# Edge counts from rows of 256 edges, with two ranges of source nodes in one column

### Which function is being tuned?

```python
def layernorm(x): m, v = x.mean(-1), x.var(-1); return (x - m) / sqrt(v + 1e-5)

def L0(x):                                   # mean over the incoming edges
    sums = segment_sum(x[src], dst, 625); counts = segment_sum(1, dst, 625)
    return sums / max(counts, 1) @ W_l.T + x @ W_r.T + b_r

def L1(x):                                   # attention over the edges and a loop at each node
    h = (x @ W).reshape(n, 4, 64)
    e = leaky_relu((h * att_src).sum(-1)[src] + (h * att_dst).sum(-1)[dst], 0.2)
    alpha = softmax of e over the edges into one node
    return relu(layernorm(segment_sum(h[src] * alpha, dst, 625) + bias + x) * gamma + beta)

def L2(x):                                   # a small network on every edge
    feat = concatenate([x[dst], x[src] - x[dst]])
    msg = relu(feat @ W1 + b1) @ W2 + b2
    return segment_sum(msg, dst, 625) / (deg + 1e-8)

def L3(x):                                   # scores and values of the first 625 edges
    ...

x = layernorm(x + L0(x)); x = layernorm(x + L1(x)); x = layernorm(x + L2(x)); x = layernorm(x + L3(x))
```

### Which lines change?

Rows have 256 edges, so there are 79 of them and at most 83 entries, with room for 84 (14 groups of six). Each entry holds two items, the even and the odd edges of its row, so that the list has room for 168 items, and layer L2 goes over 168 (28 turns). A node of sources below 375 is marked 1 in its column of 375, one from 375 on is marked 2048 in column `src - 375`, so that one matmul of 375 columns replaces the two of an item; the two ranges are separated when `adj` is copied out. The source one-hot compares with a column number and multiplies by a weight, both read per partition. The targets of the even items come from one VectorE instruction for six of them, those of the odd items from ScalarE. The loop is written out as 14 groups without a branch, each with six tile numbers loaded. A test made of two more loads of `dst` (one edge on, 2048 edges on) decides whether this form or a plain one, in a hardware loop, is run: it is this form when the edges are sorted and no two equal targets are 2048 edges apart. The last product of the linear part moves into the loop.

```diff
-ET = 128
+ET = 256
 TILES = -(-E // ET)
 TAIL = E - (TILES - 1) * ET
-LOW_TILES = TILES - 128
 U = 6
 TOGETHER = 4
 HALF = U // 2
 GROUP = 6
 GROUPS = 3
-WIDE = GROUP * GROUPS
-DVE_HOTS = 2
-FAST_WIDE = -(-(TILES + NT - 1) // WIDE)
-FAST_ITEMS = FAST_WIDE * WIDE
+FAST_GROUPS = -(-(TILES + NT - 1) // GROUP)
+FAST_TWOS = FAST_GROUPS * GROUP
+FAST_ITEMS = 2 * FAST_TWOS
 FAST_TURNS = FAST_ITEMS // U
-ALL_WIDE = -(-(TILES * NT) // WIDE)
-ALL_ITEMS = ALL_WIDE * WIDE
+ALL_GROUPS = -(-(TILES * NT) // GROUP)
+ALL_TWOS = ALL_GROUPS * GROUP
+ALL_ITEMS = 2 * ALL_TWOS
 ALL_TURNS = ALL_ITEMS // U
-REST_CHUNK = (ALL_ITEMS - FAST_ITEMS) // 2
+REST_CHUNK = (ALL_TWOS - FAST_TWOS) // 2
...
+LOWER = 3 * NP
+UPPER = 2 * NP
+HEAVY = 2048
+FAR = 8
+ROUND = float(1 << 23)
 SPLIT = 256
+MOST = ALL_TWOS * (2 * E + 1)
...
+        c3 = c2 + GROUPS * GROUP * 2 * LOWER
+        hot_src = halves[:, c2:c3].rearrange("p (j k r s) -> p j k r s", j=GROUPS, k=GROUP, r=2)
+        plain_src = halves[:, c2:c2 + GROUP * 2 * NW].rearrange("p (k r s) -> p k r s", k=GROUP, r=2)
+        c4 = c3 + GROUPS * 2 * GROUP * 128
+        hot_dst = halves[:, c3:c4].rearrange("p (j r k s) -> p j r k s", j=GROUPS, r=2, k=GROUP)
...
+        def two_item(turn, k, r):
+
+            return bass.ds(2 * GROUP * turn + (2 * k + r - 2 * GROUP), 1)
+
+        def twos(ap, r):
+
+            return ap.rearrange("p (i r) -> p i r", r=2)[:, :, r]
...
+            load_edges(dst_i, dst, 0, True, dst_loaded)
+            load_edges(src_i, src, 0, False, src_loaded)
+            load_edges(dst_next, dst, 1, False, shifted_loaded)
+            load_edges(dst_far, dst, FAR * ET, False, shifted_loaded)
...
+            def hots(g, j, before, aparts):
+                if before is not None:
+                    act.wait_ge(hots_used[j], before)
+                for k in range(GROUP):
+                    last = nc.scalar.activation(apart[:, j, k, :], iota16[:, 0:128], ACT.Abs, bias=t_dst[:, two_item(g, k, 1)],
+                                                scale=-1.0)
+                last.then_inc(apart_done, 1)
+                act.wait_ge(apart_done, aparts)
+                nc.scalar.activation(hot_dst[:, j, 1, :, :], apart[:, j, :, :], ACT.Relu, bias=ones[:, 0:1],
                                      scale=-1.0).then_inc(dst_built[j], 1)
 
-            act.wait_ge(list_read, 1)
-            n = act.value_load(count[0:1, 0:1], min_val=0, max_val=ALL_ITEMS)
-            hots(1, first=True)
-            linear_out(NT - 2)
+            act.wait_ge(list_read, 2)
+            n = act.value_load(count[0:1, 0:1], min_val=0, max_val=MOST)
+            with act.If(n <= FAST_TWOS):
+                for g in range(1, FAST_GROUPS + 1):
+                    use, j = divmod(g - 1, GROUPS)
+                    hots(g, j, use or None, g)
+                    if g < 3:
+                        linear_out(NT - 3 + g)
...
+            with act.If(n <= FAST_TWOS):
+                act.wait_ge(adj_done, 1)
+                for b in range(NT):
+                    nc.scalar.activation(adj[0:NP, b, LOWER:N], ps[0:NP, b, 0:UPPER], ACT.Relu, bias=below[0:NP, :],
+                                         scale=1.0 / HEAVY).then_inc(adj_copied_a, 1)
+                    copy(adj[0:NP, b, 0:LOWER], ps[0:NP, b, 0:LOWER]).then_inc(adj_copied_a, 1)
...
+            dve.wait_ge(shifted_loaded, 96)
+            step(V.tensor_tensor(against[:, 0:ET], dst_f[:, :], dst_next, ALU.is_gt))
+            step(V.tensor_tensor(against[:, ET:2 * ET], dst_f[:, :], dst_far, ALU.is_equal))
+            settle()
+            step(V.tensor_reduce(odd[:, :], against[:, :], AX.X, ALU.add))
+            settle()
+            V.scalar_tensor_tensor(entries[:, :], odd[:, :], float(ALL_TWOS), has_sum[:, NT - 1:NT], ALU.mult,
+                                   ALU.add).then_inc(entries_ready, 1)
...
+                two = slice(2 * lo, 2 * (lo + w))
+                for r in range(2):
+                    V.tensor_copy(twos(t_src[:, two], r), ps[:, r, 0:w])
+                    V.tensor_scalar(twos(t_dst[:, two], r), ps[:, 2 + r, 0:w], 1.0, None, ALU.subtract)
+                    V.tensor_copy(twos(t_tile[0:1, PAD + 2 * lo:PAD + 2 * (lo + w)], r), ps[0:1, 5, 0:w]).then_inc(done, 1)
...
+            def hots(g, j, before):
+                if before is not None:
+                    dve.wait_ge(hots_used[j], before)
+                column = slice(GROUP * (g - 1), GROUP * g)
+                V.tensor_tensor(hot_dst[:, j, 0, :, :], iota16[:, 0:128].unsqueeze(1).to_broadcast([128, GROUP, 128]),
+                                t_dst16[:, column].unsqueeze(2).to_broadcast([128, GROUP, 128]), ALU.is_equal)
+                for k in range(GROUP):
+                    for r in range(2):
+                        at = two_item(g, k, r)
+                        last = V.tensor_scalar(hot_src[:, j, k, r, :], iota16[:, 0:LOWER], t_column[:, at], t_weight[:, at],
+                                               ALU.is_equal, ALU.mult)
+                last.then_inc(src_built[j], 1)
...
+            with dve.If(n <= FAST_TWOS):
+                for g in range(1, FAST_GROUPS + 1):
+                    use, j = divmod(g - 1, GROUPS)
+                    hots(g, j, use or None)
+                for b in range(NT):
+                    upper, lower = adj[0:NP, b, LOWER:N], adj[0:NP, b, 0:UPPER]
+                    dve.wait_ge(adj_copied_a, 2 * b + 1)
+                    step(V.tensor_scalar(upper, upper, ROUND, ROUND, ALU.add, ALU.subtract))
+                    dve.wait_ge(adj_copied_a, 2 * b + 2)
+                    settle()
+                    V.scalar_tensor_tensor(lower, upper, -float(HEAVY), lower, ALU.mult, ALU.add).then_inc(adj_copied_v, 1)
...
-            hots(1, first=True)
-            with dve.Fori(2, FAST_WIDE + 1) as g:
-                hots(g)
...
-                tiles = tiles_at(WIDE * g + (PAD - WIDE), WIDE)
-                for j in range(GROUPS):
-                    pe.wait_ge(src_built[j], g)
-                    pe.wait_ge(dst_built[j], g)
-                    for k in range(GROUP * j, GROUP * (j + 1)):
-                        mm(ps[:, bass.ds(tiles[k], 1), :], hot_dst[:, k, :], hot_src[:, k, 0:512], False, True)
-                        last = mm(flat[:, bass.ds(tiles[k] * 128 + 2560, 128)], hot_dst[:, k, :], hot_src[:, k, 512:NW],
-                                  False, True)
...
+            def last_linear():
+                pe.wait_ge(lin_read, 4)
+                linear(NT - 1)
+
+            with pe.If(n_items <= FAST_TWOS):
+                pe.wait_ge(lin_read, 2)
+                for b in range(NT):
+                    mm(ps[:, b, 0:LOWER], zeros[:, 0:128], zeros[:, 0:LOWER], True, True)
+                for g in range(1, FAST_GROUPS + 1):
+                    use, j = divmod(g - 1, GROUPS)
+                    group = PAD + 2 * GROUP * (g - 1)
+                    _, tiles = nc.values_load_multi_w_load_instructions(
+                        twos(t_tile[0:1, group:group + 2 * GROUP], 0), engines=[mybir.EngineType.PE], min_val=0, max_val=NT - 1,
+                        skip_runtime_bounds_check_because="a node tile's number: one of 0 to NT - 1, or 0 where no item is")
+                    pe.wait_ge(src_built[j], use + 1)
+                    pe.wait_ge(dst_built[j], use + 1)
+                    for k in range(GROUP):
+                        tile = tiles[k]
+                        for r in range(2):
+                            last = mm(ps[:, bass.ds(tile, 1), 0:LOWER], hot_dst[:, j, r, k, :], hot_src[:, j, k, r, :],
+                                      False, True)
                     last.then_inc(hots_used[j], 1)
-
-            with pe.Fori(1, FAST_WIDE + 1) as g:
-                adjacency(g)
-            with pe.If(n_items > FAST_ITEMS):
-                with pe.Fori(FAST_WIDE + 1, ALL_WIDE + 1) as g:
-                    adjacency(g)
-            mm(ps[:, 6, :], zeros[:, 0:128], zeros[:, :], False, True).then_inc(adj_done, 1)
-            pe.wait_ge(lin_read, 2 * NT - 2)
-            linear(NT - 1)
-
-            pe.wait_ge(adj_copied_v, 3)
-            pe.wait_ge(adj_copied_a, 3)
-            for n in range(NT * NT):
-                s, d = n // NT, n % NT
-                last = nc.tensor.transpose(ps[0:NP, n // 4, (n % 4) * NP:(n % 4 + 1) * NP], adj[0:NP, d, s * NP:(s + 1) * NP],
-                                           ident[0:NP, 0:NP])
-                if n % 4 == 3 or n == NT * NT - 1:
-                    last.then_inc(adjT_done, 1)
+                    if g == 2:
+                        last_linear()
+                mm(ps[:, 4, 0:LOWER], zeros[:, 0:128], zeros[:, 0:LOWER], False, True).then_inc(adj_done, 1)
```

More of the change, by code:

```diff
@@ L88, in program @@
         b1_row = sb("b1_row", [128, HID], f32)
[L90 to L99, removed]
+        src_i = sb("src_i", [128, ET], i32)
+        dst_i = sb("dst_i", [128, ET], i32)
+        src16 = sb("src16", [128, ET], f16)
+        dst_f = sb("dst_f", [128, ET], f32)
```

(190 more changed lines are left out.)

132 lines of the change are left out of this document (61 added, 71 removed).

### What did one profiled run look like?

How to read it: one execution, slowest core, us unless ns; L and a number is a source line. 1 busy time by engine, 2 the same in 40 slices (tenths; PEclk the granted TensorE clock), 3 DMA queues, 4 the chain that set the end, 5 groups by cost and what they waited for, 6 DMA issues and landing times.

```text
span 586.9 us, 8979 instructions
## 1 busy us (share of the span) xinstructions
PE 448.8 (76%) x2119; PEld 316.8 (54%) x2120; DVE 390.9 (67%) x992; ACT 287.0 (49%) x754; POOL 232.3 (40%) x221
## 2 busy tenths in 40 slices
PE   4986667899587769787979868879878888897840
PEld 2533334578333324466757656767666666675640
DVE  3486688376799792666867756767766777673525
ACT  1185677315846503454646645556545555561410
POOL 4500000101756400455665644555645555536040
PEclk9988899899766978898998978899988989888985
DMA  7500000000000002455564544455544545530001
GB/s 170 164 1 0 0 0 1 1 1 0 2 0 1 2 0 71 130 143 159 160 172 136 162 135 132 140 165 142 164 140 131 166 142 160 152 107 5 0 3 44
DMA packets 20439, 49.91 MB, mean 85 GB/s; under 512 B 4403, under 2 KB 8653, under 8 KB 20414
## 3 DMA queue, kind: packets, MB, share of 16 engines
q0 software_dynamic: 13120, 42.49, 25.6%
q1 hardware_dynamic: 6120, 5.95, 3.6%
q10 hardware_dynamic: 1174, 1.16, 0.7%
HBM read 47.66 MB, written 1.93 MB: 84 GB/s over the span
## 4 chain that ended last, share of the span: by engine, by line
PE 62%; DVE 12%; issue 11%; ACT 6%; another core or an unknown queue 3%; DMA 3%; POOL 1%; ACTq 0%; DVEq 0%
PE ps L973 57%; DVE q_sb L798 3%; PE ps L1187 2%; DMA w_lr<-in_L_gnn_W_r 2%; ACT arena L438 2%; DVE x L779 2%; DVE arena L882 1%; ACT arena L448 1%; DVE stats L723 1%; POOL al_g L390 1%; ACT xT L403 1%; PE ps L987 1%; ACT arena L403 1%; PE ps L1251 1%
## 5 line engine op out<-in xcount | busy, mean ns | idle before, releaser
L361 POOL DMA_INDIRECT arena<-q_table,gidx x162 | 160.0, 988 | 164.8 <-issue 49.7
L882 DVE TENSOR_TENSOR arena<-arena,ps 128x512 f32<-128x512 f32 x162 | 110.9, 684 | 58.8 <-PE ps L973 39.1
L973 PE MATMUL ps<-parts,hotT 125*128 x324 | 116.1, 442 | 31.3 <-issue 15.7
L973 PE MATMUL ps<-whole,hot 128*128 128x256 f32 x324 | 113.5, 434 | 17.0 <-issue 17.0
L973 PE MATMUL ps<-rounded,hot 128*128 128x256 f32 x324 | 100.5, 393 | 0.2 <-DVE rounded L888 0.2
L403 ACT ACTIVATE hotT<-ps 125x128 fp32r<-125x128 f32 x162 | 44.7, 276 | 98.4 <-PE ps L1187 58.4
L553 ACT ACTIVATE whole<-arena 128x256 f32<-128x256 f32 x162 | 67.6, 417 | 28.2 <-DVE arena L882 18.5
L973 PEld LDWEIGHTS ps<-parts,hotT 125*128 125x128 f32 x324 | 56.0, 206 | 40.6 <-issue 39.9
L973 PE MATMUL ps<-arena 128*128 128x512 f16 (+1 forms) x334 | 56.7, 329 | 23.8 <-issue 21.2
L888 DVE SCALAR_TENSOR_TENSOR rounded<-arena,rounded 128x256 fp32r<-128x256 f32 x162 | 68.7, 424 | 8.8 <-issue 5.0
L973 PEld LDWEIGHTS ps<-rounded,hot 128*128 128x128 f32 x324 | 65.6, 205 | 13.2 <-issue 3.0
(11 more groups left out here) (182 smaller groups left out, 563.4 us busy)
## 6 DMA issues: line engine op xcount, KB each, us to landing
arena<-q_table,gidx POOLq DMA_INDIRECT x162
q_table<-q_sb SPq DMA_DIRECT2D x5, 250.0 KB
w_sb<-in_L_gnn_W SPq DMA_DIRECT2D x1, 1024.0 KB, 13.6
x<-in_x ACTq DMA_DIRECT2D x1, 625.0 KB
out<-x SPq DMA_DIRECT2D x5, 125.0 KB
w_sb<-in_L_gnn_W SPq DMA_DIRECT2D x1, 512.0 KB, 12.4
arena<-in_dst SPq DMA_DIRECT2D x1, 312.5 KB
w_lr<-in_L_gnn_W_l ACTq DMA_DIRECT2D x1, 256.0 KB, 6.6
```

The costliest lines, as they stand in the source:

```text
L361: pool.indirect_dma_start(ring[:, k, :], None, q_dram[:, :], bass.IndirectOffsetOnAxis(ap=gidx[:, k:k + 1], axis=0)).then_inc(gathered[k], 16)
L882: V.tensor_tensor(ring[:, k, :], ring[:, k, :], ps[:, 5 + k % 2, :], ALU.add).then_inc(summed[k], 1)
L973: return nc.tensor.matmul(o, a, b, start=start, stop=stop, skip_group_check=True)
```

### What were the times without the change?

| | |
|---|---|
| time, median of 3 runs | 594.33 us (587.11 to 596.15) |
| profiled execution: time / span | 588.75 us / 586.9 us |
| granted TensorE clock, mean over the span | 0.894 |
| busy: TensorE / VectorE / ScalarE / GpSimd | 448.8 (76%) / 390.9 (67%) / 287.0 (49%) / 232.3 us (40%) |
| chain that ended last | TensorE 62%, VectorE 12%, issue 11%, ScalarE 6% |

### What was expected?

The prediction took VectorE to replace TensorE as the limit in building the counts; -26 us there, +0.5 for copying out and +10.6 for L2 gave about -15 us, from 594.33 to 579, stated as 580 us, 8 in 10 between 571 and 592.

### Did it help?

Run time went up by 4.9%.

The changed kernel took 620.68 us (median of 10 runs, 617.96 to 622.68); the kernel before took 592.86 us beside it (585.85 to 596.15). The ratio is 1.0494, with a 95% interval of 1.0449 to 1.0539: about 5% slower. Ratios and intervals in this text leave out the slow executions, those over 1.5% above the fastest of their kernel, and the medians count all. The profiled execution has a span of 622.2 us where the kernel before had 586.9 us. These two profiles differ by 35.3 us, 7.5 us more than the medians (27.8 us).

A forecast was written before the change was run, and what follows sets the result against it.

The forecast's parts named there:

- L2's extra turn: Layer L2's item loop: 168 items instead of 162 at 1.77 us each, 10.6 us more, all on the path.
- the idle time of the counts' loop: Building the counts: 21.2 us of TensorE's idle time is issue, from 18 tile numbers and a turn's branch.
- 25.5 us earlier: Building the counts: they end about 26 us earlier, against about 0.5 us more for copying them out.
- VectorE become the limit: Building the counts: TensorE needs about 35 us for 168 items, so VectorE sets the pace, 52 us for 14 groups.
- the predicted 3.7 us: Counts' loop, VectorE: twelve source one-hots every 0.23 us and six targets in one 0.96 us instruction, per group.
- 15 us had been forecast: Whole kernel: -26 + 0.5 + 10.6, about -15 us, from 594.33 to 579, stated as 580 us.
- the spacing of one-hots with one per-partition operand: Counts' loop, VectorE: from 0.30 us at 640 columns and 0.16 us at 128, 375 columns come every 0.23 us.
- the two operands and the odd number of columns: Counts' loop rival: VectorE loses its fast rate, a group takes 6 us or more, kernel about 605 us; slower by over 2% 0.07.
- about 1 us after the 28.4 us of before: Start of the counts: about 1 us later, because the list needs more small VectorE steps.
- 0.5 us was forecast: Copying the counts out: costs about 0.5 us more.

### Why was the prediction wrong?

**The main cause.** The kernel became 5% slower because TensorE's load of 27 tile numbers, at the head of each of six passes of layer L2's loop, went from 2.35 us to 6.40 us. Such a load reads consecutive numbers into registers. It took 0.087 us a number when the first number lay on a multiple of 16 bytes and 0.237 us when it lay 8 bytes off one (2.35 / 27 and 6.40 / 27). The code of that loop is untouched; the extra turn of six items moved its start from element 12 of the list (byte 48) to element 18 (byte 72). With the list moved by 8 bytes and nothing else changed, the changed kernel took 592.45 us, the time of the kernel before (ratio 0.9986, 0.9925 to 1.0046). With the same move the kernel before, which has none of the change, took 619.35 us in one run beside 590.66 us, and its six loads 6.39 us each.

**What the prediction missed: it priced L2's extra turn by its items alone.** It put 168 items instead of 162 at 1.77 us each, 10.6 us. Nothing stood in its sum for the tile numbers that TensorE loads at the head of a pass. The term for the items was about right: between the changed kernel with the list moved and the changed kernel with 27 turns lie 9.6 us by the medians and some 12 us by the ratios (1.3 us of it are one slow load of nine numbers that the kernel with 27 turns does not have). But the loop became 41.4 us longer in the profile (288.85 to 330.21). Six loads at 4.05 us more are 24.3 us, and with the turn that makes some 34 us. The other 7 us aren't assigned. The granted clock of the stretch went from 0.92 to 0.89, and the first matmuls after a long load ran at 0.50, the lower level of 1.2 GHz, but some of those after a short load did too. The 7 us are also no more than profiles of one form of this loop differ by: with 28 turns and quick loads it took 293.4, 297.0, 297.5 and 302.4 us in the four profiles of the changed kernel that have the list moved.

**What it misread: the idle time of the counts' loop.** It took 21.2 us of issue for the tile numbers and the branch of a turn, without asking why only five of nine turns had it (from 30 to 111 us: total, times, the longest):

```profile
PE ps L973 <- issue: 21.2, 5, 4.7
```

The load instructions of that loop were in the trace: five of 4.28 us, 21.4 us together, and four of 1.6 us. The number of columns, the count of numbers and the branch are the same in all nine; what alternates with the slow loads is the address. Had that been seen, the shift of L2's loop by one turn would have been a rival with a price: 27 x 0.15 x 6 = 24 us.

**The counts: the mechanism was right, the size wrong.** They were to be ready 25.5 us earlier (26 less 0.5 for copying them out) and were so by 7.9 us (108.94 against 116.88). The prediction had VectorE become the limit in place of TensorE. It did, but at 4.32 us a group of six entries and not at the predicted 3.7 us: this is one group of the changed kernel, from 58.88 to 63.20.

```profile
58.88 0.94 DVE L759 TENSOR_TENSOR arena<-iota,t_dst 128x768 f16<-128x768 f16 x1
59.74 3.53 DVE L764 TENSOR_SCALAR arena<-iota,t_column,t_weight 128x375 f16<-128x375 f16 x12
63.20 0.94 DVE L759 TENSOR_TENSOR arena<-iota,t_dst 128x768 f16<-128x768 f16 x1
```

Over 14 groups that is 8.7 us, half of the 17.6 us that were missing. The other half is a start 5.2 us later than forecast, 2.7 us in one group beside GpSimd, and 1.1 us more in copying out; all three are told below. So even with quick loads the changed kernel was no faster than the kernel before (592.45 us, ratio 0.9986), where 15 us had been forecast.

The prediction had carried the spacing of one-hots with one per-partition operand over to those with two. With one operand in place of two a group took 3.59 us, close to the 3.7; with 376 columns instead of 375 it stayed at 4.32 us. The prediction had named the two operands and the odd number of columns as what could slow VectorE to 6 us a group, with a kernel of about 605 us. The two operands did slow it, the odd number did not, and the cost was 0.6 us a group and not 2.3. That the kernel came out slower is no merit of that warning, which had the slowdown in VectorE and not in TensorE's loads.

**The start.** VectorE's first one-hot came at 34.59 us and not, as forecast, about 1 us after the 28.4 us of before. Nearly 3 of those 6 us are one small conversion of 84 columns, which took 2.94 us beside a GpSimd addition of equal length (POOL is GpSimd, DVE is VectorE):

```profile
30.16 2.94 POOL L389 TENSOR_TENSOR tmp<-x,rows 125x1280 f32<-125x1280 f32 x1
...
30.23 2.94 DVE L737 CAST t_dst<-t_dst 128x84 f16<-128x84 f32 x1
```

A second such meeting is inside the counts' loop, where one group's twelve one-hots took 6.20 us instead of 3.53 us while GpSimd's addition of 3.00 us ran. Before, that addition waited for the last linear product and fell behind the loop (113.80 us); the change moved the product into the loop and brought the addition forward. The trace shows the two engines' spans side by side; in the changed kernel no run took one of the two away.

```profile
48.43 6.20 DVE L764 TENSOR_SCALAR arena<-iota,t_column,t_weight 128x375 f16<-128x375 f16 x12
...
49.79 3.00 POOL L393 TENSOR_TENSOR x_bias<-x_bias,tmp 125x1280 f32<-125x1280 f32 x1 [16.69 <-ACT x_bias L455]
```

The kernel before shows one instruction both ways. Its first target one-hot began during GpSimd's addition, which ended at 29.88 us, and took 1.56 us. In the run with the list moved it began after that addition had ended (27.12 + 2.93, at 30.05 us) and took 0.26 us. First the kernel before, then the same with the list moved:

```profile
26.95 2.93 POOL L337 TENSOR_TENSOR tmp<-x,rows 125x1280 f32<-125x1280 f32 x1
28.37 1.56 DVE L690 TENSOR_SCALAR arena<-iota,t_dst 128x128 f16<-128x128 f16 x1 [1.54 <-issue]
...
27.12 2.93 POOL L337 TENSOR_TENSOR tmp<-x,rows 125x1280 f32<-125x1280 f32 x1
30.16 0.26 DVE L690 TENSOR_SCALAR arena<-iota,t_dst 128x128 f16<-128x128 f16 x1 [1.54 <-issue]
```

The Trainium skill, page "SBUF — State Buffer", section "Who interferes with whom", says that VectorE's two-port modes and GpSimd share a pair of ports, and whoever comes second waits for the whole instruction of the other. The rows above agree with that: 2.94, 6.20 and 1.56 us beside an addition, 0.26 us after one.

**Copying the counts out** took 7.21 us instead of 5.60 us, 1.6 us more where 0.5 us was forecast.

### What carries over to other kernels?

When a loop's trip count or start moves, look at every load of its head: here a block of consecutive numbers read into registers cost 0.087 or 0.237 us a number by its address, and the stride of a pass decided whether all passes were quick, all slow, or the two took turns. Choose the stride and the start as multiples of 16 bytes, and when a group of like idle times alternates, ask what alternates with it before carrying a mean over. A spacing measured for an instruction holds for its form; one more per-partition operand makes another form (4.32 us a group here where 3.59 us were had without it).

### What did the runs show of the hardware?

A load of several consecutive 4-byte numbers from SBUF into TensorE's registers has two rates here. On a multiple of 16 bytes: 9 numbers in 0.85 to 0.88 us, 18 in 1.6 us, 27 in 2.35 us. Eight bytes off: 2.18 us, 4.28 us, 6.40 us. Six numbers taken with a step of two cost 1.46 us, 0.24 us each, which is the slow rate, and they do so with the list moved by 8 bytes as without. The Trainium skill, page "Runtime: NRT & Kernel Launch", section "Instruction fetch mechanics", gives about 0.2 us a register even in bulk, for the registers that the runtime has loaded. The slow loads, at 0.24 us, are near that; the quick ones, at 0.087 us, are not. Other offsets than 0 and 8 bytes weren't tried.

VectorE took a comparison and a multiplication by a constant in the time of the comparison alone (322 and 325 ns for 375 columns in f16); a multiplication by a per-partition value made it 382 ns. Other pairs of operations weren't tried.
